# Second cross attention: maxima as 64-row products, value products in three blocks

### What is the reference?

```python
def _L1_xattn_ref(x, y, Wq, bq, Wkv, bkv, Wo, bo):
    h = 16
    dh = d // h                                   # 8
    q = (jnp.einsum('bld,ed->ble', x, Wq) + bq).reshape(b, l, h, dh)
    kv = (jnp.einsum('bmc,ec->bme', y, Wkv) + bkv).reshape(b, m, h, 2 * dh)
    k, v = (kv[..., :dh], kv[..., dh:])
    att = jax.nn.softmax(jnp.einsum('blhd,bmhd->blmh', q, k) * scale, axis=2)
    out = jnp.einsum('blmh,bmhd->blhd', att, v).reshape(b, l, d)
    return jnp.einsum('bld,ed->ble', out, Wo) + bo
x = x + jnp.tanh(g_xattn[1]) * _L1_xattn_ref(_layernorm(x), ctx_768, ...)
```

### What was edited?

The four heads of a group are laid out anew (order 0, 2, 1, 3), so that a pair's two heads lie in different halves of the 128 rows. The product for a maximum now reads only the 64 rows of its head's half; the maxima of the two heads alternate, in the same slot. The value products are issued in three slots (for four, four and five key tiles) instead of seven; in these slots the next score comes first, then the value products, then the helper items. In the other slots the score still stands after the first helper item. ScalarE copies a slot's q or k product after the exponential of the next slot instead of its own. A slot's two maxima are in slots 0, 1, 3, 4, 6, 8, 10 and 12.

```diff
-    ATTEND = {2: (0,), 4: (1,), 6: (2,), 8: (3,), 10: (4,), 12: (5,), 0: (6,)}
+    ATTEND = {4: (0, 1), 8: (2, 3), 0: (4, 5, 6)}
-    MAX_SLOTS = (0, 1, 2, 2, 3, 4, 5, 6, 6, 7, 8, 9, 10, 10, 11, 12)
-    ROWS = 2 * QD
+    MAX_SLOTS = (0, 0, 1, 1, 3, 3, 4, 4, 6, 6, 8, 8, 10, 10, 12, 12)
+    HALF = P // 2
...
-        def heads_rows(p):
-
-            return ROWS * (p % 2)
+        def head_row(p, j):
+
+            return HALF * j + QD * (p % 2)
+
+        def half(j):
+            return slice(HALF * j, HALF * (j + 1))
...
                 def maximum(b, p, k, f, bank):
-                    c0, w = CHUNK[k % NC]
-                    j, q = divmod(k // NC, TB)
+                    c0, w = CHUNK[k // 2 % NC]
+                    j, q = k % 2, k // 2 // NC
...
-                    pe.matmul(helper[:, bank, 0:w], q16[:, group(p), 2 * (p % 2) + j, q * P:(q + 1) * P],
-                              k16[:, group(p), c0:c0 + w], start=True, stop=True).then_inc(filled, 1)
+                    pe.matmul(helper[:, bank, 0:w], q16[half(j), group(p), 2 * (p % 2) + j, q * P:(q + 1) * P],
+                              k16[half(j), group(p), c0:c0 + w], start=True, stop=True).then_inc(filled, 1)
...
                         for t, slot in enumerate(items(p, first, last)):
+                            if t in ATTEND:
+
+                                next_score(b, p, t, last, base + turn_place)
                             for v in ATTEND.get(t, ()):
...
                             for i, it in enumerate(slot):
-                                if i == 1:
+                                if i == 1 and t not in ATTEND:
                                     next_score(b, p, t, last, base + turn_place)
...
-                            if len(slot) < 2:
+                            if len(slot) < 2 and t not in ATTEND:
                                 next_score(b, p, t, last, base + turn_place)
...
-                            for it in slot:
+
+                            for f, it in waiting:
                                 if it[0] == "q":
-                                    keep_q(b, it[1], base + k, k % BANKS)
-                                elif it[0] == "k":
-                                    keep_k_hi(it[2], base + k, k % BANKS)
-                                k += 1
+                                    keep_q(b, it[1], base + f, f % BANKS)
+                                else:
+                                    keep_k_hi(it[2], base + f, f % BANKS)
+                            waiting = [(k + i, it) for i, it in enumerate(slot) if it[0] in "qk"]
+                            k += len(slot)
...
-    a["n_wq"] = q.reshape(D, NG, P)
-    a["n_bq"] = qb.reshape(P, NG)
-    a["n_wk"] = k.reshape(C1, NG, P)
+    halves = [0, 2, 1, 3]
+    a["n_wq"] = q[:, :, halves].reshape(D, NG, P)
+    a["n_bq"] = qb[halves].reshape(P, NG)
+    a["n_wk"] = k[:, :, halves].reshape(C1, NG, P)
```

More of the change, by code:

```diff
@@ L1404, in place_queries @@
                     for j in range(GH):
-                        rows = slice(j * QD, (j + 1) * QD)
+                        rows = slice(head_row(j // 2, j % 2), head_row(j // 2, j % 2) + QD)
                         pool.tensor_copy(q16[rows, n % NG, j, :], qc[rows, n % 2, :]).then_inc(q_placed, 1)
@@ L1604, in batch @@
                 def batch(b, par, first, last):
-                    base, k = fill_base(b, first), 0
+                    base, k, waiting = fill_base(b, first), 0, []
                     for p in range(NP):
@@ L1617, in batch @@
                                 keep_acc(b - 1, NP - 1)
-                            for it in slot:
+                            for f, it in waiting:
                                 if it[0] == "q":
-                                    keep_q(b, it[1], base + k, k % BANKS)
-                                elif it[0] == "k":
-                                    keep_k_hi(it[2], base + k, k % BANKS)
-                                k += 1
+                                    keep_q(b, it[1], base + f, f % BANKS)
[3 more added lines that the diff above has]
+                            k += len(slot)
+                        assert not waiting
                     if last:
@@ L1673, in maximum @@
                 def maximum(p, k, f, bank):
-                    w = CHUNK[k % NC][1]
+                    w = CHUNK[k // 2 % NC][1]
                     dve.wait_ge(filled, f + 1)
@@ L1677, in maximum @@
                     if k == MAXIMA - 1:
-                        c = heads_rows(p) + HROW
+                        c = head_row(p, 0) + HROW
                         dve.wait_ge(freed, f + 1)
-                        dve.tensor_reduce(mu[:, :, c:c + QD + 1:QD].rearrange("a q j -> a j q"),
-                                          mx[:, p % 2, :].rearrange("a (j q c) -> a j q c", q=TB, c=NC), AX_X,
+                        dve.tensor_reduce(mu[:, :, c:c + HALF + 1:HALF].rearrange("a q j -> a j q"),
+                                          mx[:, p % 2, :].rearrange("a (q c j) -> a j q c", q=TB, c=NC), AX_X,
                                           ALU.max).then_inc(mu_ready, 1)
@@ L1687, in shift_queries @@
                     for j in range(2):
-                        rows = slice(heads_rows(p) + j * QD, heads_rows(p) + (j + 1) * QD)
+                        rows = slice(head_row(p, j), head_row(p, j) + QD)
                         own = q16[rows, group(p), 2 * (p % 2) + j, :]
```

### What did one profiled run look like?

The page is one execution under the profiler, slowest core; times in us unless marked ns, Lnnn a source line. Parts: engine busy times, 40 slices in busy tenths (PEclk is TensorE's granted clock), DMA queues, the critical chain, the costliest instruction groups (busy, mean ns, idle before and its releaser), DMA issues. The chain is left out here.

```text
span 3159.1 us, 58846 instructions
## 1 busy us (share of the span) xinstructions
PE 2847.9 (90%) x17020; PEld 1526.9 (48%) x17020; DVE 2373.1 (75%) x5021; ACT 1875.2 (59%) x3471; POOL 395.7 (13%) x456
## 2 busy tenths in 40 slices
PE   3799999999999999999988888599999999999496
PEld 2155454555545455555466666344433434443265
DVE  3788888888888888885555655488887887888554
ACT  1077676777768677779833433156665665666542
POOL 1200202010020201000011111110000000000364
PEclk7599999999999999999979988699999999999698
DMA  2100000000000000000000000020000000000012
GB/s 77 64 6 0 17 0 17 1 14 5 0 17 0 18 1 9 1 0 1 0 1 1 1 1 1 20 113 6 9 9 2 9 10 5 7 2 1 16 41 72
DMA packets 16882, 45.49 MB, mean 14 GB/s; under 512 B 3711, under 2 KB 10208, under 8 KB 15537
## 3 DMA queue, kind: packets, MB, share of 16 engines
q1 hardware_dynamic: 13874, 36.68, 3.4%
q0 software_dynamic: 2752, 5.64, 0.7%
HBM read 37.33 MB, written 4.92 MB: 13 GB/s over the span
## 5 line engine op out<-in xcount | busy, mean ns | idle before, releaser
L597 ACT ACTIVATE wa_prob<-wa_banks,wa_lift 128x512 f32<-128x512 f32 (+1 forms) x832 | 576.6, 693 | 287.4 <-DVE wa_prob_lo L671 194.1
L671 DVE TENSOR_TENSOR wa_prob_lo<-wa_prob,wa_prob_hi 128x512 f16<-128x512 f32 (+1 forms) x832 | 626.5, 755 | 99.0 <-ACT wa_prob_hi L597 98.0
L597 ACT ACTIVATE wa_prob_hi<-wa_banks,wa_lift 128x512 f16<-128x512 f32 (+1 forms) x832 | 577.2, 694 | 0.0
L1676 DVE TENSOR_REDUCE na_mx<-na_helper 128x1 f32<-128x401 f32 x1024 | 533.4, 568 | 50.4 <-PE na_helper L1462 36.1
L632 DVE TENSOR_REDUCE wa_mx<-wa_banks 128x401 f32 (+1 forms) x896 | 489.7, 570 | 77.1 <-PE wa_banks L450 75.2
L1612 ACT ACTIVATE na_prob<-na_scores 128x512 f32<-128x512 f32 (+1 forms) x832 | 443.5, 601 | 82.1 <-PE na_scores L1522 80.4
L1462 PE MATMUL na_helper<-na_k,na_q 128*128 128x401 f16 x1024 | 333.4, 343 | 6.2 <-DVE na_qc L1650 1.6
L468 PE MATMUL wa_banks<-wa_q_hi,wa_ctx_hi 97*128 (+3 forms) x832 | 320.5, 385 | 10.9 <-DMA wa_q_hi<-wa_shift 7.2
L478 PE MATMUL wa_pacc<-wa_prob_lo,wa_rows_hi 128*97 128x512 f16 (+1 forms) x832 | 317.9, 382 | 11.1 <-DVE wa_prob_lo L671 11.1
L531 PE MATMUL wa_pacc<-wa_prob_hi,wa_rows_hi 128*97 128x512 f16 (+1 forms) x832 | 320.5, 385 | 0.2
L469 PE MATMUL wa_banks<-wa_q_lo,wa_ctx_hi 96*128 (+3 forms) x832 | 319.0, 383 | 0.0
(11 more groups left out here) (285 smaller groups left out, 3967.2 us busy)
## 6 DMA issues: line engine op xcount, KB each, us to landing
wa_ctx_rows<-ctx_rows SPq DMA_DIRECT2D x8, 630.5 KB, 4.5
wa_ctxT<-ctxT SPq DMA_DIRECT2D x8, 606.6 KB
na_ctxT<-ctxT SPq DMA_DIRECT2D x8, 606.6 KB
ew_e_w<-e_w SPq DMA_DIRECT2D x1, 4608.0 KB, 20.8
ew_e_w<-e_w SPq DMA_DIRECT2D x1, 2304.0 KB, 27.4
ex_y_tokens<-ex_made SPq DMA_DIRECT2D x8, 256.0 KB, 5.1
all_x<-x SPq DMA_DIRECT2D x1, 1024.0 KB, 8.3
rw_r_wq<-r_wq SPq DMA_DIRECT2D x1, 1024.0 KB
```

Source lines behind the costliest of these rows:

```text
L597: ins = act.activation(out, scores[0:keys(t), score_slot(t, par), :], ACT.Exp, scale=UNSPLIT, bias=lift[0:keys(t), :])
L671: dve.tensor_tensor(prob_lo[ks, prob_slot(t), :], prob[ks, prob_slot(t, WRING), :], prob_hi[ks, prob_slot(t), :], ALU.subtract).then_inc(l ...
L1676: dve.tensor_reduce(mx[:, p % 2, k:k + 1], helper[:, bank, 0:w], AX_X, ALU.max).then_inc(freed, 1)
```

### How fast was the old version?

| | before |
|---|---|
| median of three runs | 3163.83 us |
| profiled execution, its time / its span | 3160.83 / 3159.1 us |
| TensorE busy | 2847.9 us (90%) |
| VectorE busy | 2373.1 us (75%) |
| ScalarE busy | 1875.2 us (59%) |
| mean granted TensorE clock | 0.936 |
| maxima on VectorE, 1024 | 533.4 us, 568 ns each |
| products for the maxima, 1024 | 333.4 us, 343 ns each |
| value product records, 3328 | 285.8 us, 392 ns each |

### Faster or slower?

Slower: a run takes 1.8% more time than it did.

The changed kernel takes 3219.41 us (median; 3207.67 to 3226.68) against 3162.77 us before: 57 us, or a factor of 1.0183 (95% interval 1.0165 to 1.020), slower. The profiled execution took 3226.68 us, the slowest of the four; in it the stage lasts 923.3 us from the first score to the last, against 864.5 us before, and its first score comes 7 us later (at 2079.9 us instead of 2072.7), which does not come of the change: with the loop written out the two first scores are at 2074.6 before and 2074.2 after.

What follows compares the result with a forecast made beforehand. TensorE was taken to bound the changed stage: 13 more tiling steps (+1.56 us a pair) less hidden maxima (-0.54) give +1.0 us a pair, +65 us in 64 pairs, hence 3225 us, range 3085 to 3275.

Steps and rivals of the forecast that it cites:

- TensorE sets the stage's pace, before and after: Stage from about 2080 to 2860 us: TensorE busy 196.5 of 200 us, VectorE 162.6, ScalarE 122.9; a pair takes about 13.5.
- A step costs about 0.12 us, 13 more a pair, 100 us in all: Changes of TensorE's tiling in a pair of heads: 27 instead of 14 at 0.12 us each, +1.56 us a pair.
- The way out of the quarters costs 0.14 us: After a value product in four quarters, the next maximum starts 0.58 us after it instead of 0.44, so leaving costs 0.14.
- Side by side only in three of eight slots, -0.54 us a pair (-35 us): Only in the three slots with value products do two maxima follow each other; one hides, 0.18 us each, -0.54 a pair.
- Value products cost the array the same, only their steps change: Value products: two passes, 0.44 us, as for 256 float32 columns; grouping seven into three blocks was counted only in steps.
- The later copies and longer blocks lie in the slack of the other engines: Later ScalarE copies, and longer blocks with VectorE living on four banks, fit those engines' slack; no time was added.
- The sum of +65 us: Whole stage: steps +1.56 us and hidden maxima -0.54 us, net +1.0 us a pair, +65 us in 64 pairs.
- The rival, that going between 64 and 128 rows is free: In the stage, 0.96 us a pair saved beside the 0.54, kernel about 3068 us; faster was given 0.24.

### Why was the prediction right, and where its terms were off?

The kernel got slower because every change of the array's tiling costs time, and the change makes more of them. Tiling is the part of TensorE's array that a product uses: all 128 rows and columns, a half of 64 rows, or a quarter of 32 columns; a step is a change of tiling from one product to the next. The changed stage works on 64 pairs of heads. Counted in the traces, a pair crosses from one tiling to another 26.3 times after the change and 13.9 times before. The 64-row maxima (the products whose row maxima VectorE takes) account for it: with them alone put into the kernel before (35 steps a pair) the kernel took 3259.1 us instead of 3162.1; with 128-row maxima put back into the changed kernel (6 steps) it took 3154.8 us instead of 3219.4.

The traces of both kernels with the loop over batches written out, where no pause disturbs the sum, divide the time between first and last score so (steps counted at full clock at 0.095 us; left over is what remains of the start-to-start times, that is, waits for banks and copies, and what a product takes longer behind a step):

| us | before, written out | after, written out | difference |
|---|---|---|---|
| steps between tilings | 85 | 159 | +74 |
| products while they hold the array | 718 | 674 | -44 |
| left over | 51 | 55 | +4 |
| at half clock | 1 | 10 | +9 |
| first to last score | 855 | 898 | +43 |

- **TensorE sets the stage's pace, before and after.** Right: it was busy for 196.5 of 200 us in both, and VectorE and ScalarE had time to spare.
- **A step costs about 0.12 us, 13 more a pair, 100 us in all.** The count is right (12.4 measured over the stage, 13 in a full pair, as the last pairs have no maxima to prepare), and the sum is near, but for a reason that the prediction did not have. From start to start a step costs 0.09 to 0.11 us: a score is 0.32 us ahead of a 64-row maximum instead of 0.216, and a maximum 0.273 us ahead of a score instead of 0.18. At 0.095 us each that is +74 us. The Trainium skill, page "TensorEngine Tiling (Array Packing)", section "Key Properties", says "Mode switching requires drain"; the trace agrees that each switch costs time, at 0.095 us. The rest stands behind the step: the weights of the next product are then not loaded ahead of it, and the first pass of a float32 product suffers most. A key projection's first pass held the array for 0.41 to 0.44 us behind each of 119 steps instead of 0.34, a query projection's 0.32 instead of 0.216, a score 0.227 instead of 0.216. The same 0.44 us show before the change, without a step, where that product had waited for a bank and its weights were loaded no earlier. These are about 22 us more than before, within what is left over in the table, and make it 0.12 us a step after all.
- **The way out of the quarters costs 0.14 us.** Off: 0.095 us of it is the step. From the first value product of a block (those issued together, here for two key tiles) to what follows it are 0.572 us, for two passes of 0.216 and the step, so 0.045 us go once with each block, however long it is.
- **Side by side only in three of eight slots, -0.54 us a pair (-35 us).** Right: the second maximum starts 3 to 4 ns after the first and takes nothing more; three for each of the 62 pairs whose maxima are made in the stage, of which the trace shows 183 hidden, 0.170 us each, are 31 us. The Trainium skill, page "TensorEngine Tiling (Array Packing)", section "Key Properties", also says "Tiles operate independently", which the trace bears out with these starts. In the five other slots the score between the halves makes two extra steps. With the score moved behind both maxima the kernel took 3163.3 us, 56 us less.
- **Value products cost the array the same, only their steps change.** Missed by 13 us: they hold the array for 199 us instead of 212, steps not counted. With 256 blocks fewer at 0.045 us, 12 of these are explained; with the hidden maxima they make the 44 us of the table.
- **The later copies and longer blocks lie in the slack of the other engines.** Right for this kernel: without the slower products behind steps the left over is about 47 us before and 29 after, so the waits fell by some 18 us. It was not right as soon as the array was relieved: with 128-row maxima in the changed kernel the gaps were 93 us against 58 in the kernel before, and of the 48 us of steps saved against that kernel only 7 us showed in the time.
- **Not in the prediction: the turn of the loop.** TensorE stands still for 6.2 us at each of two turns instead of 3, and then runs at 1.2 GHz for 17 and 20 us; before, the clock fell for 3.4 us at one turn. Written out, the changed kernel takes 24.6 us less and the kernel before 10.5 us less, so this is about 14 of the 57 us.

The sum of +65 us met +57 us in part by luck, since terms that it did not have cancelled: 4 us less for the steps, 4 more for the hidden maxima, 13 less for the value blocks, 18 less for waits, 9 more for half clock at the stage's start, and 14 more for the turns of the loop. Each of these is good to a few us. The rival, that going between 64 and 128 rows is free, is refuted by the starts in the trace and by the 97 us that the 64-row maxima alone cost.

### What carries over to other kernels?

Count the changes of tiling in the issue order of TensorE before splitting small products over the array. A hidden 401-column product saves 0.17 us here, and the two steps around the pair cost 0.19 us, so by this estimate, which no run tried for a lone pair, halves pay only where several pairs stand together, or beside other products of the same tiling. A float32 product behind a step costs another 0.1 us. Where the steps are taken out, look for the next limit at once: here four PSUM banks drained in order by an engine that was busy for 167 of 200 us took back most of it. And look at the turn of a hardware loop in the trace: a pause of some microseconds there costs itself, and then the clock that it loses.

### What did the runs show of the hardware?

- A step between 128x128, 64x128 and 128x32 tilings costs 0.09 to 0.11 us at full clock, in each direction and between any two of them that occur here.
- At a step the load of the next product's weights starts with that product (7 ns or less ahead in nine of ten); without a step it starts 0.17 to 0.21 us ahead (medians for scores and maxima before). The loads of these products last 0.09 to 0.11 us.
- The first pass of a float32 product whose weights were not loaded ahead holds the array for 0.10 us more (400 columns: 0.44 us against 0.34; 256 columns: 0.32 against 0.216), be it behind a step or behind a wait.
- Two 64-row products in different halves take the time of one (0.34 us for both records, starts 3 to 4 ns apart), each with its own weights.
- The turn of the loop stops TensorE for 2.8 to 3.3 us from start to start in two kernels and 6.5 to 7.2 us in four others with another order of the first slot. After the short stops the granted clock was at 1.2 GHz for 0 to 7 us, after the long ones for 7 to 20 us. With the loop written out there was neither. The Trainium skill, page "Runtime: NRT & Kernel Launch", section "Instruction fetch mechanics", says that a taken branch whose target is not in the instruction window has to fetch it first, by DMA; in the 7 us around the changed kernel's first turn the trace shows DMA traffic on the two instruction queues alone (seven packets), which agrees with that. Why one order waits twice as long is not settled.
